# Second rows of the last four token blocks: plain load and two VectorE adds in place of an accumulating load

### What does this kernel compute?

```python
x = x + attention(layernorm(x))
y = layernorm(x)                                   # 8192 tokens of 128
top_v, top_i = top_k(softmax(y @ gate_w.T), 2)     # two experts for each token
out = 0
for e in range(8):
    h = silu(y @ w1[e] + b1[e])                    # 128 -> 512
    out = out + (h @ w2[e] + b2[e]) * comb_w[..., e:e+1]
x = x + out
```

### What does the change do?

For blocks 12 to 15 the first rows are loaded plainly into four new buffers `first_got`, one for each block, and VectorE makes two adds for each of these blocks: `got`, then `first_got`, the second waiting for the first. Blocks 0 to 11 keep the accumulating load. The ring `got` has five buffers where it had four, so a block's loads wait for the add of the block five before it instead of four.

```diff
-N_GOT = 4
+N_GOT = 5
+LAST_PLAIN = 4
...
+        first_got = [sb(f"first_got{i}", [P, SUB, D]) for i in range(LAST_PLAIN)]
...
+        def plain(b):
+
+            return b >= NB - LAST_PLAIN
...
                 for j in range(SUB):
+                    if plain(b):
+                        nc.gpsimd.indirect_dma_start(
+                            first_got[b - NB + LAST_PLAIN][:, j, :], None, rows_out,
+                            bass.IndirectOffsetOnAxis(ap=slots[:, b, 0, j:j + 1], axis=0)).then_inc(s[f"got0_{b % N_GOT}"], 16)
+                        continue
                     nc.gpsimd.indirect_dma_start(
                         xres[:, b * SUB + j, :], None, rows_out,
                         bass.IndirectOffsetOnAxis(ap=slots[:, b, 0, j:j + 1], axis=0),
...
             def add(b):
 
                 after(dve, f"got1_{b % N_GOT}", fills(b, N_GOT) * (SUB * 16), alone=True)
+                if plain(b):
+                    n = b - NB + LAST_PLAIN
+                    nc.vector.tensor_tensor(batch(xres, b), batch(xres, b), got[b % N_GOT][:], ALU.add
+                                            ).then_inc(s["first_added"], 1)
+                    after(dve, f"got0_{b % N_GOT}", fills(b, N_GOT) * (SUB * 16), alone=True)
+                    after(dve, "first_added", n + 1)
+                    nc.vector.tensor_tensor(batch(xres, b), batch(xres, b), first_got[n][:], ALU.add
+                                            ).then_inc(s["combined"], 1)
+                    return
```

More of the change, by code:

```diff
@@ L250, in build @@
             h_psum h_silu h_high h_low y_psum yT_saved yo_tr yo_ready stored0 stored1 stored2
-            clear_in got0_0 got0_1 got0_2 got0_3 got1_0 got1_1 got1_2 got1_3 combined out_in""".split()
+            clear_in got0_0 got0_1 got0_2 got0_3 got0_4 got1_0 got1_1 got1_2 got1_3 got1_4 first_added combined out_in""".split()
         s = {n: sem(n) for n in names}
```

### Where does the old version spend its time?

The page is one execution under the profiler, slowest core; times in us unless marked ns, Lnnn a source line. Parts: engine busy times, 40 slices in busy tenths (PEclk is TensorE's granted clock), DMA queues, the critical chain, the costliest instruction groups (busy, mean ns, idle before and its releaser), DMA issues.

```text
span 629.6 us, 10649 instructions
## 1 busy us (share of the span) xinstructions
PE 522.2 (83%) x2913; PEld 417.9 (66%) x2913; DVE 453.7 (72%) x1410; ACT 296.2 (47%) x658; POOL 373.0 (59%) x318
## 2 busy tenths in 40 slices
PE   3899899889898898983206999999999999879991
PEld 2777777767777777763104888877777777657770
DVE  6688788777688767756233778868778777777782
ACT  2445333323333333221202777756776665656671
POOL 3333467667767767766640000288858888875885
PEclk9999799989899999985555999999999999899996
DMA  9428867758877701111148467789989999778965
GB/s 308 117 67 266 311 234 266 256 181 287 285 254 264 248 29 37 36 37 35 54 185 283 175 240 261 243 257 269 288 274 283 287 293 290 231 227 261 297 181 129
DMA packets 66827, 134.23 MB, mean 213 GB/s; under 512 B 8144, under 2 KB 26704, under 8 KB 61648
## 3 DMA queue, kind: packets, MB, share of 16 engines
q1 hardware_dynamic: 51408, 116.23, 52.5%
q0 software_dynamic: 15360, 17.32, 12.5%
HBM read 29.83 MB, written 62.54 MB: 147 GB/s over the span
## 4 chain that ended last, share of the span: by engine, by line
PE 32%; issue 6%; POOL 4%; DVE 3%; ACT 2%; another core or an unknown queue 2%; SPq 2%; DMA 2%; POOLq 1%; ACTq 0%; DVEq 0%
PE qp L424 3%; PE kvp L422 3%; PE kvp L423 3%; PE qp L422 3%; PE kvp L424 3%; PE qp L423 3%; POOL xres L768 2%; PE gate_wo L417 2%; PE rows L417 2%; POOL got L764 2%; PE conv L422 2%; PE kv L422 2%; PE conv L424 1%; PE kv L423 1%
## 5 line engine op out<-in xcount | busy, mean ns | idle before, releaser
L727 POOL DMA_INDIRECT rows_in<-yrow,slots x128 | 124.5, 973 | 58.2 <-issue 32.6
L764 POOL DMA_INDIRECT got<-rows_out,slots x64 | 67.3, 1052 | 107.2 <-issue 107.2
L768 POOL DMA_INDIRECT xres<-rows_out,slots x64 | 103.1, 1611 | 19.5 <-issue 18.9
L1081 DVE TENSOR_TENSOR hl<-hf,hh 128x512 fp32r<-128x512 f32 x156 | 108.8, 697 | 5.4
L1079 DVE CAST hh<-hf 128x512 fp32r<-128x512 f32 x156 | 70.0, 448 | 42.8 <-ACT hf L697 36.3
L697 ACT ACTIVATE hf<-qp,wst 128x512 f32<-128x512 f32 x104 | 72.2, 695 | 45.8 <-PE qp L424 35.0
L622 ACT ACTIVATE yrow<-xres,nb,rs 128x128 f32<-128x128 f32 x64 | 26.4, 482 | 55.7 <-DVE nb L949 49.4
L422 PE MATMUL conv<-xnT_h,wconv_h 128*128 128x512 f32 x80 | 35.5, 443 | 18.8 <-DVE oT L993 18.8
L697 ACT ACTIVATE hf<-kvp,wst 128x512 f32<-128x512 f32 x52 | 36.2, 696 | 31.5 <-PE qp L424 12.0
L422 PE MATMUL qp<-xT_h,wst 128*128 128x512 f32 x104 | 45.8, 440 | 1.6 <-DVE xT_l L1049 1.6
L749 POOL TENSOR_TENSOR rs<-ve,half 128x8 f32<-128x8 f32 x20 | 36.2, 1809 | 18.0 <-DVE ve L823 17.4
(11 more groups left out here) (188 smaller groups left out, 1428.1 us busy)
## 6 DMA issues: line engine op xcount, KB each, us to landing
wst<-wres SPq DMA_DIRECT2D x39, 1030.5 KB
rows_out<-tail SPq DMA_DIRECT2D x28, 1280.0 KB
xg<-rows_in SPq DMA_DIRECT2D x39, 272.0 KB
rows_out<-yo SPq DMA_DIRECT2D x39, 256.0 KB
wraw<-in_w_experts SPq DMA_DIRECT2D x8, 512.0 KB, 4.3
out_x<-xres SPq DMA_DIRECT2D x16, 256.0 KB
rows_in<-tail SPq DMA_DIRECT2D x9, 272.0 KB, 4.3
rows_in<-yrow,slots POOLq DMA_INDIRECT x128
```

The costliest lines, as they stand in the source:

```text
L727: nc.gpsimd.indirect_dma_start(rows_in, bass.IndirectOffsetOnAxis(ap=slots[:, f, k, j:j + 1], axis=0), rows_of(f)[:, j, :], None).then_inc ...
L764: nc.gpsimd.indirect_dma_start(got[b % N_GOT][:, j, :], None, rows_out, bass.IndirectOffsetOnAxis(ap=slots[:, b, 1, j:j + 1], axis=0)).the ...
L768: nc.gpsimd.indirect_dma_start(xres[:, b * SUB + j, :], None, rows_out, bass.IndirectOffsetOnAxis(ap=slots[:, b, 0, j:j + 1], axis=0), com ...
L1081: nc.vector.tensor_tensor(hl[c][:], hf[c][:], hh[c][:].bitcast(F32), ALU.subtract).then_inc(s["h_low"], 1)
```

### How fast was the old version?

| | |
|---|---|
| time, median of 3 runs | 628.88 us (625.06 to 636.22) |
| profiled execution: its time / its span | 631.49 / 629.6 us |
| TensorE matmul busy | 522.2 us (83%) |
| VectorE busy | 453.7 us (72%) |
| GpSimd busy | 373.0 us (59%) |
| loads into `got` (L764), x64 | 67.3 us, mean 1052 ns |
| accumulating loads into `xres` (L768), x64 | 103.1 us, mean 1611 ns |
| mean granted TensorE clock | 0.922 |

### Did it help?

The kernel now needs 1.9% more time.

The kernel became slower: 647.07 us in the median (637.59 to 654.16, 10 runs) against 631.25 us (625.06 to 638.56, 10 runs) of the kernel before beside it, a ratio of 1.0191 with a 95% interval of 1.0129 to 1.0253. Ratios here are taken over each kernel's undisturbed executions alone, so they differ from the ratios of the medians. It is the first rows whose load was changed; the title names the second rows, which were loaded plainly before as well. The profiled execution of after took 651.02 us with a span of 649.2 us; the profiled one of before took 631.49 us with a span of 629.6 us. So the span grew by 19.6 us.

What follows compares the result with a forecast made beforehand. GpSimd's loads of the last four blocks were taken to set the end; block 15 starting at 607.9 puts the last rows at 620.2, the last add near 620.3 instead of 626.1, hence 623.4 us, range 618.5 to 628.0.

Steps and rivals of the forecast that it cites:

- forecast gain of 5.5 us: At the kernel's end: last add starts near 620.3 instead of 626.1 us, shrinking the span by about 5.5 us, under 1%.
- Loading a block's first rows plainly, the second half of its loads, saves 2.4 us of GpSimd's time.: GpSimd's last four blocks: about 2.4 us saved in each of three and 2 in the last, 9 in all.
- The last tiles finish when they finished before: Ahead of block 15: a tile's store still issued at 603.36 lands at 605.8, so loads start at 607.9, not 611.55.
- 607.9 + 10.6 + 2: Block 15 on GpSimd: start, 10.6 us of issue and 2 us behind it, given as 620.2 for the last rows.
- Block 12's start stays.: GpSimd's block 12 still starts at 572.17, since it waited for a tile's store that landed at 570.12.
- The adds end the kernel: VectorE's end: seven adds of 0.65 us before the last, reached about 620; last add and output store take 3.6 us.
- A fifth buffer only keeps block 15 from waiting.: Ring of load buffers: the fifth only spares block 15 the wait for block 11's add; no separate gain given.
- The strongest way to a slower end: Last rows: plain rows leave the queue no faster, land at 626; extra add and wait give 630.5 us; no own chance.

### Why was the prediction wrong?

The main cause: while GpSimd issues an unbroken run of plain loads 1.25 us apart, the signals that TensorE has finished a product come late, so ScalarE's next step of the tile (an activation) starts late. The last tiles (from tile 33's first activation to tile 38's last) take 60.4 us instead of 39.3. That is 21.1 us on the path to the end, against a forecast gain of 5.5 us. Late starts of these activations sum to 22.8 us, where they summed to 5.4 before. With the same loads in groups of four, GpSimd waiting for each group to land, these tiles took 37.1 us, though the pauses themselves made the kernel slower (a ratio of 1.0278). With three memsets of GpSimd behind each load of a first row, which put those loads 1.94 us apart, they took 44.7 us, and the kernel's ratio fell from 1.0191 to 0.9983 (0.991 to 1.0057).

The forecast was 623.4 us, 5.5 us less than before. The change made 647.07 us of 631.25. Step by step:

- *Loading a block's first rows plainly, the second half of its loads, saves 2.4 us of GpSimd's time.* It held, with a bit more: a block of loads took 13.1 us before, and after it block 13 began 10.4 us behind block 12. What was saved was then waited away, 14.45 us ahead of block 14 and 6.43 us ahead of block 15.
- *The last tiles finish when they finished before, so the tile's store that was issued at 603.36 before lands at 605.8 and lets GpSimd start block 15's loads at 607.9.* This is the step that failed. It took the tiles as a fixed clock and GpSimd's loads as a follower. That store was issued at 623.59, and block 15 began at 626.43. The tiles were slowed by the very loads that were to become quicker, a cost that the sum put at nothing. (Its own figures, 607.9 + 10.6 + 2, give 620.5 for the last rows and not 620.2; that changes nothing here.)
- *Block 12's start stays.* It moved from 572.17 to 575.39, ahead of the first changed load; the two profiled executions differ by 2.7 us at tile 33 already, and no run was made to explain that part.
- *The adds end the kernel, each 0.65 us, with 3.6 us from the landing of the last rows to the end.* It held in part: eight adds of 0.68 to 0.69 us were the last work of VectorE, 638.59 to 643.98. But the output of these blocks stood in SyncE's queue behind the last tile's store at 642.99, and the end came 5.2 us after the last add, where before it came after 2.8 us. So here too the late tiles set the time.
- *A fifth buffer only keeps block 15 from waiting.* With the fifth buffer alone and the accumulating loads kept, the last tiles took 38.2 us, so it is not the cause. It has a part in how far the loads can run ahead: with four buffers and the plain loads the longest wait of ScalarE in the last tiles was 6.38 us, with five 13.53. The ratio hardly differs, 1.0175 (1.0081 to 1.0269) against 1.0191.
- *The strongest way to a slower end is that plain rows leave the queue no faster, 630.5 us.* That was not it. The landing of the rows didn't lag: the last ones landed 1.7 us behind the end of the last load, where before it was 2.0. The tiles ahead of them lagged.

What could have been seen before: the kernel before had hold-ups of 1 to 4 us as well, only small ones. One stands in ScalarE's timeline before, where it waited for TensorE's transposes beside the accumulating loads. Its label, "remote", is the one that the 13.53 us wait has:

```profile
561.88 0.58 ACT L676 CAST xT_h<-rows 128x512 fp32r<-128x512 f32 x1 [4.21 <-remote]
```

None of them stands ahead of the first of GpSimd's loads of results, at about 403 us: for each of the 40 products until then TensorE's signal is recorded 0.013 to 0.015 us behind the product's end. The first stage of the kernel before shows the same. There GpSimd issues indirect stores into `rows_in`: all 47 recorded signals of TensorE ahead of the first of them (72.6 us) come on time, then, until 400 us, 58 of the 119 that come while one is issued or within 2 us after it are over 0.1 us late, and 1 of the 112 others. Summed over all tiles the activations started late by 23.8 us before and 45.7 after. So a coupling between GpSimd's loads and the tiles could be suspected from the profile before, and the forecast took it for nothing. The kernel with blocks 8 to 15 plain, where long hold-ups came beside blocks 8 to 11 too (one of 8.0 us, ending at 537.87), shows that they go where the plain loads go.

A second, smaller cost came with the stop. By the table of windows (us, busy us and instructions of PE, PEld, DVE, ACT and POOL, granted clock, DMA share, GB/s), TensorE stood nearly idle in the first stretch and then worked at a granted 0.50, the lower of its two levels, 1.2 GHz, for 5 us:

```profile
582.84:597.07 14.23, 3.62 (x16) 2.34 (x16) 1.72 (x3) 0.69 (x2) 9.67 (x11) 0.82 0.39 125
597.07:602.10 5.03, 3.01 (x7) 2.46 (x8) 3.65 (x9) 3.96 (x10) 0.00 (x0) 0.50 0.37 107
```

A matmul of 128x512 took 0.63 us there (599.65) and 0.39 to 0.40 us before the stop. Of the 60.4 us this is little: the matmuls started 0.43 us apart there and 0.23 before the stop, which for seven of them makes an estimate of 1.4 us.

What stays open is which part of the chip holds the signal. Some things can be left out. ScalarE did not linger: TensorE's signal is recorded at 596.98, 0.09 us before ScalarE went on. Nor did ScalarE wait for the tile's weights, whose last landing is recorded at 578.61. Nor did it wait for instructions: the records of the instruction queues hold no packet between 587.21 and 600.92 us. And the transfers were not at their limit: the 16 DMA engines were busy for 0.39 of that stop. What is left is that TensorE ended late or that its signal arrived late. The starts of later matmuls, up to 586.49, speak against the first, since TensorE had gone on to two more products by then; but the ends of matmuls are modelled, so this is an argument and not shown. The Trainium skill, "Perfetto Trace Analysis", section "Tensor Engine Instruction (MATMUL, LD_WEIGHTS)", says the same of the ends: the profiler works out the end of a matmul from its size and a delay of SBUF. The Trainium skill adds in that section that the signal is sent when PSUM has acknowledged that all bytes are written. The trace fits both: for the matmul recorded as ended at 582.69 the signal came 14.3 us later, where ahead of GpSimd's first such load it came within 0.015 us of the recorded end each time.

The Trainium skill, "SBUF — State Buffer", in "SBUF: two separate sides", states that "A DMA cannot be slowed by a compute op, and vice versa", since the ports of engines and of DMA are disjoint. The runs do not test the ports: beside the loads an activation still took 0.69 us, and what came late was TensorE's signal. But whoever takes from that sentence that tiles lose nothing beside loads is put right by the measurement, 21.1 us. Transfers as such do not hold the signal: in the 64 us of tiles before GpSimd's first load the kernel before had the DMA engines busy for 0.64 with SyncE's transfers, GpSimd idle, and no signal late. Whether GpSimd's issuing of its loads or the moving of their bytes does it was not tried by itself.

### What carries over to other kernels?

Before making one engine's loads quicker, look in the trace for what runs beside them and for waits of other engines whose releaser is named "remote" or "unknown": if such waits begin only where the loads begin, the two may be coupled, which a run with wider spaced loads can tell, and closer loads can cost more than they save. Slow operations between quick ones (here the accumulating loads) can act as the pauses that let the rest run. When a stretch is changed to be denser, put the stores of the work beside it, not only its own rows, into the sum as a term that may move.

### What did the runs show of the hardware that was not expected?

- Beside indirect loads that GpSimd issued without a break, 1.25 us apart, TensorE's signals came late and ScalarE's next step with them, by up to 13.53 us; ScalarE went on 0.4 to 1.7 us after the last load of the run. With at most four loads before a wait for their landing, no such delay in the last tiles was over 1 us; at a spacing of 1.94 us for half of the loads it was at most 2.5 us. With a ring of four buffers in place of five, one wait of 5.93 us ended within such a run. In the first stage of the kernel before, signals of TensorE were late around GpSimd's indirect stores too (58 of 119, against 1 of 112 away from them).
- In the kernel before an accumulating load of 128 rows cost GpSimd 1.61 us in the mean (1.54 to 2.06), a plain one 1.05 us (0.94 to 1.51), each as a rule with 0.30 us in front of it.
- Waiting for four plain loads to land before issuing the next cost GpSimd 2.33 to 4.18 us each time.
